# The second hop layer's node work: bias b2 added by TensorE, one VectorE operation instead of two, and one of four normed pieces moved from ScalarE to VectorE

## The diff under test

The bias b2 is written into the PSUM bank by a matmul of three bf16 rows ahead of the product, which then accumulates on it. VectorE reads the bank once, with one operation that rectifies and adds the residual; the bias addition and its semaphore go. Of the four pieces of the outer norm ScalarE keeps three, and VectorE does the first. The stages behind `mz` come one turn earlier, the store too, and the store waits for both engines.

```diff
+        def norm_piece_dve(q, name, u, z, y, scale, shift):
+            nc.vector.tensor_scalar(rows(y)[:, 0, :], rows(z)[:, 0, :], scale[:, 0:1], shift[:, 0:1], ALU.mult, ALU.add).then_inc(q[name][u], 1)
+
-        def norm_pieces(q, name, u, z, y, scale, shift):
-            for j in range(G):
+        def norm_pieces(q, name, u, z, y, scale, shift, groups=range(G)):
+            for j in groups:
                 last = nc.scalar.activation(rows(y)[:, j, :], rows(z)[:, j, :], ACT.Identity, bias=shift[:, j:j + 1], scale=scale[:, j:j + 1])
...
 SyncE
-                            n = h - 17
+                            n = h - 16
                             if t.valid(n):
+                                t.value(q["my"], n)
+                                t.value(q["my_v"], n)
+                                sp.wait_ge(s_tp, 4)
                                 t.passed(q["my"], n)
+                                t.passed(q["my_v"], n)
                                 sp.dma_start(unit_rows(to_table, t.row(n, UNIT)), n_out[:, n % 4, :]).then_inc(q["st"][n], 16)
...
 TensorE, n = h - 8
                                 t.passed(q["mhid"], n)
-                                t.passed(q["madd"], n - 1)
-                                product_rows(ps[7], m_hid[:, n % 2, :], W["L1_W2"]).then_inc(q["mmix"][n], 1)
+                                t.passed(q["mz"], n - 1)
+                                bias_rows(2, ps[7])
+                                for j in range(G):
+                                    last = nc.tensor.matmul(ps[7][:, j * P:(j + 1) * P], m_hid[:, n % 2, j * P:(j + 1) * P], W["L1_W2"][:, :],
+                                                            start=False, stop=(j == G - 1))
+                                last.then_inc(q["mmix"][n], 1)
...
 ScalarE
-                            n = h - 12
+                            n = h - 11
...
                                 norm_root(q, "msd", n, stat_values(m_stats, n, 2), m_sd[:, n % 4, :])
-                            n = h - 14
+                            n = h - 13
                             if t.valid(n):
                                 t.passed(q["msh"], n)
                                 t.passed(q["st"], n - 4)
-                                norm_pieces(q, "my", n, n_z[:, n % NS, :], n_out[:, n % 4, :], m_rs[:, n % 4, :], m_sh[:, n % 4, :])
+                                norm_pieces(q, "my", n, n_z[:, n % NS, :], n_out[:, n % 4, :], m_rs[:, n % 4, :], m_sh[:, n % 4, :], range(1, G))
...
 VectorE, n = h - 9
                                 t.passed(q["mmix"], n)
                                 t.passed(q["my"], n - NS)
-                                nc.vector.tensor_tensor(rows(n_z[:, n % NS, :]), rows(ps[7][:, :]), bias, ALU.add).then_inc(q["madd"][n], 1)
+                                t.passed(q["ny"], n)
+                                nc.vector.scalar_tensor_tensor(out=n_z[:, n % NS, :], in0=ps[7][:, :], scalar=0.0, in1=n_y[:, n % NS, :],
+                                                               op0=ALU.max, op1=ALU.add).then_inc(q["mz"][n], 1)
...
-                            n = h - 13
+                            n = h - 12
                             if t.valid(n):
                                 t.passed(q["mrs"], n)
                                 shift_rows(q, "msh", n, m_stats, m_rs, m_sh)
+                            n = h - 13
+                            if t.valid(n):
+                                t.passed(q["msh"], n)
+                                t.passed(q["st"], n - 4)
+                                norm_piece_dve(q, "my_v", n, n_z[:, n % NS, :], n_out[:, n % 4, :], m_rs[:, n % 4, :], m_sh[:, n % 4, :])
...
-                            n = h - 10
-                            if t.valid(n):
-                                t.passed(q["madd"], n)
-                                t.passed(q["ny"], n)
-                                nc.vector.scalar_tensor_tensor(out=n_z[:, n % NS, :], in0=n_z[:, n % NS, :], scalar=0.0, in1=n_y[:, n % NS, :],
-                                                               op0=ALU.max, op1=ALU.add).then_inc(q["mz"][n], 1)
...
-                            n = h - 11
+                            n = h - 10
                             if t.valid(n):
                                 t.passed(q["mz"], n)
...
                                 pair_stats(q, n, "mbn", rows(n_z[:, n % NS, :]), m_stats[:, n % 4, :, :])
```

More of the change, by code:

```diff
@@ L1331, in hop_l2_phase @@
         def hop_l2_phase(acc_table, to_table):
-            q = take(N_UNITS, ["nz", "nbn", "nsd", "nrs", "nsh", "ny", "ntr", "ncp", "nlin", "nhid", "mlin", "mhid", "mmix", "madd", "mz",
-                               "mbn", "msd", "mrs", "msh", "my"],
+            q = take(N_UNITS, ["nz", "nbn", "nsd", "nrs", "nsh", "ny", "ntr", "ncp", "nlin", "nhid", "mlin", "mhid", "mmix", "mz",
+                               "mbn", "msd", "mrs", "msh", "my", "my_v"],
                      [("acc", 16), ("first", 16), ("second", 16), ("st", 16)])
@@ L1352, in hop_l2_phase @@
                 m_stats, m_sd, m_rs, m_sh = several("mstats", 4, (2, 6)), several("msd", 4, (G,)), several("mrs", 4, (G,)), several("msh", 4, (G,))
-                bias = wide["L1_b2"][:, :].unsqueeze(1).to_broadcast([P, G, D])
                 block = sub.enter_context(nc.Block())
@@ L1517, in body @@
                                 norm_pieces(q, "ny", n, n_acc[:, n % NS, :], n_y[:, n % NS, :], n_rs[:, n % 4, :], n_sh[:, n % 4, :])
-                    dual_turns(act, body, lag=14, lead=3)
+                    dual_turns(act, body, lag=13, lead=3)
                 @block.vector
```

## The computation

```python
def _layernorm(x, axis=-1, eps=1e-05):
    m = jnp.mean(x, axis=axis, keepdims=True)
    v = jnp.var(x, axis=axis, keepdims=True)
    return (x - m) / jnp.sqrt(v + eps)

def _L1_gnn_ref(x, edge_src, edge_dst, W1, b1, W_self, W_neigh, b_sage, W2, b2):
    h = jax.nn.relu(x @ W1 + b1)
    ...
    h2 = jax.nn.relu(h @ W_self + h_neigh @ W_neigh + b_sage)
    return jax.nn.relu(h2 @ W2 + b2)
...
    x = _layernorm(x + _L1_gnn_ref(x, src, dst, ...), axis=-1)
```

## Where the time went without the edit

| what | value |
|---|---|
| time, median of 3 runs | 8271.21 us |
| profiled execution: its own time | 8237.31 us |
| profiled execution: span | 8235.7 us |
| granted TensorE clock, mean | 0.877 of full speed |
| TensorE matmul busy | 5767.6 us (70%) |
| VectorE busy | 5127.7 us (62%) |
| ScalarE busy | 4322.5 us (52%) |
| GpSimd busy | 5637.1 us (68%) |
| `hop_nz` first and last written by L1548 | 3618.1 and 4986.7 us |

### Profiler output for the unedited kernel

How to read it: one execution, slowest core, us unless ns; L and a number is a source line. 1 busy time by engine, 2 the same in 40 slices (tenths; PEclk the granted TensorE clock), 3 DMA queues, 4 the chain that set the end, 5 groups by cost and what they waited for, 6 DMA issues and landing times. The chain is left out here.

```text
span 8235.7 us, 145584 instructions
## 1 busy us (share of the span) xinstructions
PE 5767.6 (70%) x31574; PEld 4064.6 (49%) x31574; DVE 5127.7 (62%) x14004; ACT 4322.5 (52%) x10294; POOL 5637.1 (68%) x4923
## 2 busy tenths in 40 slices
PE   0222227777777667777777777888877777799998
PEld 0222225656566545555565555666643333355554
DVE  1222214544444445577787785777777777799999
ACT  0000002234444445568888896888853233377777
POOL 0777777767777776646665664444447777799999
PEclk7555558999999889889999998999989998899999
DMA  9888876779999999988888898999942223244443
GB/s 316 303 286 289 291 256 188 216 234 328 323 329 336 295 199 243 237 251 261 265 266 266 275 280 253 306 307 309 306 144 86 92 94 96 95 147 147 147 147 122
DMA packets 1310955, 1921.00 MB, mean 233 GB/s; under 512 B 169869, under 2 KB 632177, under 8 KB 1310672
## 3 DMA queue, kind: packets, MB, share of 16 engines
q1 hardware_dynamic: 1098502, 1471.88, 52.2%
q0 software_dynamic: 150528, 289.36, 17.3%
q10 hardware_dynamic: 61690, 157.43, 5.2%
HBM read 1036.71 MB, written 929.20 MB: 239 GB/s over the span
## 5 line engine op out<-in xcount | busy, mean ns | idle before, releaser
L670 POOL DMA_INDIRECT hop_raw<-R,idx_g x784 | 847.8, 1081 | 473.6 <-issue 394.1
L679 POOL DMA_INDIRECT T<-hop_rows,idx_s x784 | 848.8, 1083 | 421.2 <-issue 217.7
L1652 POOL DMA_INDIRECT layer_raw<-R,idx_g x392 | 435.6, 1111 | 571.7 <-issue 561.9
L789 PE MATMUL ps<-ident,first_raw 128*128 128x128 f32 x392 | 109.0, 433 | 812.9 <-DMA first_raw<-in_x_dram,idx_g 812.9
L646 POOL DMA_INDIRECT edges_raw<-R,idx_g x392 | 429.6, 1096 | 218.1 <-issue 184.5
L670 POOL DMA_INDIRECT first_raw<-in_x_dram,idx_g x392 | 417.7, 1066 | 225.7 <-issue 123.6
L810 ACT COPY first_xt<-ps 128x512 f32<-128x512 f32 x98 | 57.4, 586 | 974.3 <-PE ps L789 974.3
L2136 POOL TENSOR_TENSOR inv_root<-f_var,minus_half 128x12 f32<-128x12 f32 x204 | 478.5, 2346 | 56.4 <-DVE f_var L2277 56.4
L1881 POOL DMA_INDIRECT s_h<-xa,idx_t x392 | 393.2, 1003 | 178.3 <-issue 127.0
L1890 POOL DMA_INDIRECT T<-att_rows,idx_s x392 | 432.1, 1102 | 119.5 <-issue 117.9
L837 DVE COPY first_rows<-row_place 128x16 f32 (+1 forms) x98 | 17.8, 182 | 791.4 <-PE ps L796 791.4
(11 more groups left out here) (301 smaller groups left out, 20287.6 us busy)
## 6 DMA issues: line engine op xcount, KB each, us to landing
T<-fill SPq DMA_DIRECT2D x196, 512.0 KB
T<-fill ACTq DMA_DIRECT2D x196, 512.0 KB
hop_na<-T SPq DMA_DIRECT2D x392, 256.0 KB
layer_nag<-T SPq DMA_DIRECT2D x196, 512.0 KB
T<-fill ACTq DMA_DIRECT2D x196, 264.0 KB
hop_nag<-T SPq DMA_DIRECT2D x196, 264.0 KB
f_ag<-T SPq DMA_DIRECT2D x196, 264.0 KB
R<-edges_rows SPq DMA_DIRECT2D x196, 256.0 KB, 14.1
```

Of the source, the lines that this page charges most:

```text
L670: nc.gpsimd.indirect_dma_start(raw[:, s, j, :], None, from_table[:, :], bass.IndirectOffsetOnAxis(ap=idx_g[:, s, j:j + 1], axis=0)).then_i ...
L679: nc.gpsimd.indirect_dma_start(to_table[:, :], bass.IndirectOffsetOnAxis(ap=idx_s[:, u % 4, j:j + 1], axis=0), rows_out[:, u % 4, j, :], None,
L1652: nc.gpsimd.indirect_dma_start(raw[:, s, j, :], None, R5[:, :], bass.IndirectOffsetOnAxis(ap=idx_g[:, s, j:j + 1], axis=0)).then_inc(q["ga ...
```

## Measured

New time over old: 1.0024, so close to no change.

The changed kernel takes 8286.62 us (median of 16 runs, 8270.49 to 8306.4), the kernel before 8270.8 us (16 runs, 8258.74 to 8277.99). The ratio is 1.0024, with a 95% interval of 1.0016 to 1.0031: slower by 0.24%, about 20 us (15.8 us between the medians), where a gain of 60 us was forecast.

What follows compares the result with a forecast made beforehand. The prediction took the loop as ScalarE-bound for most of each pass. Savings of 63 to 81 us less 10 for the matmul gave 53 to 71, taken as 60: 8271 less 60 is 8211 us, range 8172 to 8256.

Steps and rivals of the forecast that it cites:

- the stretch once per pass: Once per pass of eight units, VectorE is late and TensorE and ScalarE follow; TensorE idles 253.6 us for `nz`.
- The busy times: Per unit, ScalarE loses one piece, 81 us in all; VectorE swaps bias addition for a piece, losing 63 us.
- what could eat part of the gain: The DMA engines' share in this phase would rise from 0.87 to about 0.91; no time was given.
- The bias matmul: TensorE gains 75 us, mostly in idle time; delays the chain once per pass, 25 passes, 10 us.
- The feared way to the other side: VectorE's store wait and TensorE's longer single-bank chain lose 2 us net per pass: about 8320 us; chance of slower 0.07.

Runs made afterwards that it cites:

- piece alone: The kernel before with the first normed piece on VectorE and 116 memsets ahead of VectorE's loop to set its place: 8244.66 us, ratio 1.0015.
- bias half alone: The changed kernel with all four normed pieces on ScalarE and 18 memsets ahead of VectorE's loop to keep its place: 8253.34 us, ratio 1.0037.

## Review

### Why the prediction was wrong

**The main cause.** VectorE's program for this phase is a loop whose instructions are fetched again at every pass, in packets of 8 KB (pages), and each time the loop goes back VectorE stops twice for them. With the change these stops grew from 2.53 and 3.54 us to 3.44 and 4.36 us, 1.73 us per turn and 35 us in 20 turns. That the stops hold the loss is shown by moving the loop: with 20 small VectorE instructions ahead of it, which by the count of its instructions take the loop from four pages to three, the stops vanish, the kernel before takes 8110.51 us and the changed one 8088.07 us. Without the stops the change gains 22.4 us; with them it loses 15.8. The swing of 38 us is about what the stops grew by. It is half of the 76 us between the forecast gain of 60 and the measured loss; the other half is that the relief is worth 22 us and not 60 even without the stops.

**The step that failed first: the stretch once per pass.** The prediction called the loop bound by ScalarE, with a stretch once per pass in which VectorE is late, and in its sum it put any change of that stretch, but for 10 us of the matmul, at nothing. The lateness was seen in the rows and taken as given; it was not asked what VectorE waited for in it. It was idle time named "issue", or put down to ScalarE operations that had ended earlier, and the DMA view had 97 instruction packets in 1100 us to explain it. The stretch is no constant: it grew by 35 us in all. That ScalarE is the fullest engine outside it was right: with the stops gone the kernel before has ScalarE busy for 1082.9 of 1100 us, though the DMA engines are then as full (share 1.00).

**The busy times: nearly right, and not the gain.** ScalarE was to lose 81 us and VectorE 63 us; for the same 196 units they lost 71 and 59. ScalarE's wait for TensorE ahead of `mhid` rose from 124.4 to 205.2 us in 1200 us and took it back. Even with the stops gone the gain is 22 us and not the 53 to 71 of the sum: the DMA share then stands at 1.00, ScalarE waits 42.6 us for TensorE and VectorE 32.2 us for loads in 1100 us. Which of these holds the rest was not tested. The prediction had named the DMA engines as what could eat part of the gain.

**The bias matmul: mis-sized.** The prediction hid it in TensorE's idle time, but for 10 us. With the matmul left out the changed kernel has a ratio of 0.9988 instead of 1.0024: 30 us (in the traces the phase takes 1376 us instead of 1405), and the loss is gone although the stops are as long as with it (3.48 and 4.57 us). So the small net loss needs both, the longer stops and the matmul; by difference from 35, 30 and the loss of 16 to 20 us, an estimate, the rest of the change gains some 45 to 50 us. The idle time of TensorE was no room for the matmul where it waits for VectorE's `mz` itself (225.3 us in 1200) and `mhid` waits for what stands behind it. In the turn of the loop that was looked at, it ran at the lower clock, 0.60 us instead of 0.39.

**The feared way to the other side: half of it came.** It had two parts. VectorE standing at its new piece until a store has landed did not happen: 0.3 us, once. The longer TensorE chain behind the single bank did, as the 30 us of the matmul.

**Why the stops grew: from the traces, not tried by itself.** Not by the place of the loop's top against the page alone: the kernel before with the changed kernel's place has 2.51 us at the first stop and a ratio of 1.0005 (its second stop, 3.99 us, has about half of the growth). Not by the matmul: without it the first stop is 3.48 us. Not by the piece: alone on the kernel before it leaves 2.58 us. What the three kernels with the long first stop share is the fused operation with its earlier stages, which was not run alone. The traces show where the time went. In all six kernels with stops the packet of the page begins 3.1 to 3.6 us after VectorE's branch at the end of the loop (means), and VectorE resumes 2.1 to 2.2 us after that. What differs is the work that VectorE still has before it when the branch is read:

| kernel | from branch to VectorE's last operation, us | from branch to page packet, us | first stop, us |
|---|---|---|---|
| before | 2.86 | 3.21 | 2.53 |
| before, loop moved by 4 | 2.76 | 3.11 | 2.51 |
| piece alone | 2.82 | 3.25 | 2.58 |
| after | 2.17 | 3.48 | 3.44 |
| after, no bias matmul | 2.18 | 3.52 | 3.48 |
| bias half alone | 2.15 | 3.55 | 3.55 |

Of the 0.91 us by which the first stop grew, 0.69 are work that no longer covers the fetch, and only 0.27 a packet that begins later. VectorE at one turn before, with the branch at 4279.54 us, and at one turn after, with the branch at 4261.31 us:

```profile
4279.19 0.67 DVE L1578 SCALAR_TENSOR_TENSOR hop_nz<-hop_nz,hop_ny 128x512 f32<-128x512 f32 x1
4279.79 0.68 DVE L1601 TENSOR_TENSOR hop_nacc<-hop_nacc,hop_na 128x512 f32<-128x512 f32 x1
...
4285.00 0.17 DVE L692 COPY idx_g<-src_place 128x4 int32 x1 [2.52 <-issue]
```

```profile
4260.70 0.69 DVE L1613 TENSOR_TENSOR hop_nacc<-hop_nacc,hop_na 128x512 f32<-128x512 f32 x1 [1.20 <-DMA hop_nacc<-hid]
...
4266.33 0.17 DVE L692 COPY idx_g<-src_place 128x4 int32 x1 [2.92 <-issue]
```

Before, the branch is read while the second `hop_nz` operation runs and the addition of `hop_nacc` still waits behind it. The change takes that operation away, VectorE now waits for the load of `hop_nacc` (25.5 us in 1200, before 4.3), and the branch is read when the addition is nearly done. So VectorE, with less to do, has less queued ahead to cover the fetch.

**The rule behind the stops.** The Trainium skill, page "Runtime: NRT & Kernel Launch", section "Instruction fetch mechanics", states that a taken branch whose target is not in the current window of pages forces a DMA fetch before execution goes on. The trace agrees: 97 packets and two stops per turn with the loop on four pages, and with it on three no stop, and no packet in the loop's steady passes. The same section gives 16 KiB for a block; here each packet has 8 KB, and moving the loop by 132 instructions leaves the boundary where a move by 4 puts it, which fits pages of 128 instructions and not of 256, so for the size of a block the measurement decides.

### What to carry to other kernels

Where an engine stands idle once per pass of a loop and the profile names "issue" or an operation long done, look at the instruction packets in the same stretch: a loop whose program lies on a page too many pays at every turn, and a few idle instructions ahead of it, which move it on its pages, can be worth more than any work taken off the engines (here 140 us against 22). Compare two versions of such a loop also with those stops gone, or the layout of the program is measured with the change. An operation taken from the end of such a loop may have covered part of the stop. And idle time of an engine is room for a new operation only if that operation may start in it: one that waits for the same producer as the work behind it lengthens the chain, here by 30 us where it ran for 79 (404 ns, 196 times).

### What the runs showed of the hardware

VectorE's instructions came in packets of 8 KB on a DMA queue of their own (q14), which the profile counts among the core's 16 DMA engines: with the DMA share of the phase at 0.87, VectorE stood 2.53 us for one page and 3.54 us for the next. A loop of 309 instructions fetched nothing per pass when it began 8 instructions behind a page boundary, and five packets per pass when it began 12 ahead of one.

In 10 us without work TensorE's granted clock fell from 0.90 to 0.50 (the 1.2 GHz level), and eight matmuls then took 2.07 us that took 1.16 us a few microseconds later. So a stop of VectorE seems to be paid in part again in TensorE's restart: with both stops gone the kernel before gained 140 us, which is 7 us per turn against 6.1 us of stops. That share was not measured by itself.
